# A vision block with top-k attention: three score tiles issued together, the embedding moved to slots 2 to 8, and the step loop written out

## The diff under test

In slot 0 TensorE now waits until every score tile of the step before has gone through its exponential, and scores tiles 0, 1 and 2 one after the other; before, it scored tile 0 there and tiles 1 and 2 in slot 1. The 28 embedding matmuls of a group lie in slots 2 to 8 instead of 0 to 7, and ScalarE's copy of the embedding is listed at slot 8 instead of 7. All 36 steps are written out on every engine with constant waits; there is no loop.

```diff
-    EMBED = (4, 4, 3, 3, 3, 3, 2, 2)
+    EMBED = (0, 0, 5, 5, 3, 3, 3, 3, 2)
...
         def all_steps(body, eng):
-            for k in range(6):
-                body(Step(k // 2, k % 2))
-            with eng.Fori(3, NG // 2 - 1) as half:
-                body(Step(half, 0))
-                body(Step(half, 1))
-            for k in range(NG - 2, NG + 4):
+            for k in range(NG + 4):
                 body(Step(k // 2, k % 2))
...
-                if t == 7 and s.runs(0):
+                if t == 8 and s.runs(0):
                     g = s.group(0)
                     act.wait_ge(embedded, g + 1)
...
-                    if q.valid and q.pair_starts:
-                        pe.wait_ge(exp_made, past(q.n - (1 if t == 1 else 2)))
+                    if q.valid and q.pair_starts and t != 1:
+                        pe.wait_ge(exp_made, past(q.n - 2))
                         if t == 0:
...
                         score(q)
                         if t:
                             score(s.tile(t + 1))
+                        else:
+                            pe.wait_ge(exp_made, past(q.n))
+                            score(s.tile(1))
+                            score(s.tile(2))
...
-                    if t < len(EMBED) and s.runs(0):
+                    if 2 <= t < len(EMBED) and s.runs(0):
                         g = s.group(0)
-                        if t == 0:
+                        if t == 2:
                             pe.wait_ge(x_loaded, 16 * G * SH * C * (g + 1))
```

## The program it belongs to

```python
tokens = jnp.einsum('bsd,hd->bsh', patches, W) + b
h = concat([cls_tok, concat([token, tokens]) + pos])          # 64 x 198 x 128
# attention on _layernorm(h), 8 heads of 16
attn = jnp.einsum('bhle,bhse->bhls', Q, K) / scale
k = min(int(FACTOR * math.log(L)), L)                         # 26
topv, top_idx = jax.lax.top_k(attn, k)
sm = jax.nn.softmax(topv, axis=-1)
attn_w = jnp.zeros_like(attn).at[bi, hi, li, top_idx].set(sm)
out = jnp.einsum('bhls,bhse->bhle', attn_w, V)
h = h + out.transpose(0, 2, 1, 3).reshape(B, L, d) @ Wo.T + bo
# experts on x = _layernorm(h), 16 experts
affinity = jax.nn.softmax(jnp.einsum('bsd,de->bse', x, gate_weight), axis=-1).transpose(0, 2, 1)
gating, index = jax.lax.top_k(affinity, 24)
h1 = jax.nn.gelu(jnp.einsum('bekd,edh->bekh', take(x, index), w1) + b1)
h = h + scatter_add(index, gating * (jnp.einsum('bekh,ehd->bekd', h1, w2) + b2))
```

## Baseline

| | |
|---|---|
| Median of 3 runs | 2421.53 us (2415.62 to 2426.02) |
| Profiled execution | 2429.64 us, span 2427.9 us |
| VectorE (DVE) busy | 2119.8 us, 87% |
| TensorE (PE) busy, matmuls | 2006.6 us, 83%, granted clock 0.852 |
| ScalarE (ACT) busy | 1566.7 us, 65% |
| GpSimd (POOL) busy | 958.3 us, 39% |
| DMA, mean rate | 47 GB/s |

### One profiled run, no edit

The page is one execution under the profiler, slowest core; times in us unless marked ns, Lnnn a source line. Parts: engine busy times, 40 slices in busy tenths (PEclk is TensorE's granted clock), DMA queues, the critical chain, the costliest instruction groups (busy, mean ns, idle before and its releaser), DMA issues. The chain is left out here.

```text
span 2427.9 us, 64166 instructions
## 1 busy us (share of the span) xinstructions
PE 2006.6 (83%) x13675; PEld 1643.6 (68%) x13675; DVE 2119.8 (87%) x10733; ACT 1566.7 (65%) x5484; POOL 958.3 (39%) x1731
## 2 busy tenths in 40 slices
PE   2576888888888889888888888898888888888888
PEld 2454676677767667766766777676677677667677
DVE  1699999998999999999999999998999989999930
ACT  1355776766767676676767666676766767676652
POOL 2132444433444443444444334344434434443441
PEclk9679889988998888898899888888988989898765
DMA  7643233444323434432244443224444313430000
GB/s 113 75 51 44 34 47 57 57 52 53 46 38 43 58 57 51 55 50 37 40 58 57 53 52 50 39 37 58 57 50 55 48 30 49 57 57 9 8 4 7
DMA packets 153187, 114.96 MB, mean 47 GB/s; under 512 B 13690, under 2 KB 148456, under 8 KB 152776
## 3 DMA queue, kind: packets, MB, share of 16 engines
q1 hardware_dynamic: 152776, 110.50, 34.1%
HBM read 90.98 MB, written 6.49 MB: 40 GB/s over the span
## 5 line engine op out<-in xcount | busy, mean ns | idle before, releaser
L645 DVE MATCH_REPLACE8 left<-top,left 128x198 f32<-128x198 f32 x2400 | 815.4, 346 | 2.8 <-issue 2.8
L582 POOL TENSOR_TENSOR prob<-left,ex 128x198 f32<-128x198 f32 x800 | 477.1, 609 | 773.1 <-DVE left L645 600.2
L632 DVE MAX8 top<-left 128x8 f32<-128x198 f32 x2400 | 739.9, 349 | 4.6 <-issue 2.8
L1264 PE MATMUL pT<-ident,prob 128*99 128x128 f32 x1600 | 375.6, 321 | 81.9 <-POOL prob L582 73.8
L963 ACT ACTIVATE nmax<-top 128x1 f32<-128x1 f32 x800 | 150.3, 200 | 435.4 <-DVE top L632 417.2
L970 ACT ACTIVATE ex<-pS,nmax 128x198 f32<-128x198 f32 x800 | 296.6, 423 | 177.9 <-DVE left L645 166.4
L632 DVE MAX8 top<-pS 128x8 f32<-128x198 f32 x800 | 251.8, 353 | 158.4 <-issue 122.5
L1264 PEld LDWEIGHTS pT<-ident,prob 128*99 128x99 f32 x1600 | 247.2, 189 | 201.2 <-issue 83.5
L1076 PE MATMUL pA<-tokWT,X 126*99 126x128 f32 (+1 forms) x1280 | 298.1, 370 | 33.9 <-ACT xn2T L941 30.2
L573 POOL TENSOR_SCALAR hotS<-tok_iota,slotv 96x198 f32<-96x198 f32 x256 | 264.6, 1034 | 117.4 <-issue 85.2
L1076 PEld LDWEIGHTS pA<-tokWT,X 126*99 126x99 f32 (+1 forms) x1280 | 271.3, 282 | 47.6 <-issue 44.8
(11 more groups left out here) (160 smaller groups left out, 3356.0 us busy)
## 6 DMA issues: line engine op xcount, KB each, us to landing
X<-in_x_dram SPq DMA_DIRECT2D x192, 150.1 KB
X<-in_x_dram SPq DMA_DIRECT2D x192, 149.3 KB
X<-in_x_dram SPq DMA_DIRECT2D x192, 148.5 KB
QM<-QT SPq DMA_DIRECT2D x256, 24.8 KB, 1.9
HR<-Hs SPq DMA_DIRECT2D x32, 198.0 KB
out_dram<-Y SPq DMA_DIRECT2D x32, 198.0 KB
PT<-in_L_tok_W_dram SPq DMA_DIRECT2D x1, 294.0 KB, 2.8
PT<-in_L_ffn_b_dram SPq DMA_DIRECT2D x6, 8.0 KB
```

The source lines that it names most:

```text
L582: pool.tensor_tensor(prob[:, q.buf, :], left[:, q.buf, :], ex[:, q.buf, :], ALU.mult) \
L632: dve.max(top[:, q.buf, 8 * r:8 * r + 8], src).then_inc(top_found[r], 1)
L645: dve.match_replace(left[:, q.buf, :], what, src, TAKEN).then_inc(taken[r], 1)
L1264: ins = pe.transpose(pT[m.bank][0:LC, at:at + 128], prob[:, m.buf, LC * c:LC * c + LC], ident[:, :])
```

## On the chip

Run time went down by 5.2%.

The changed kernel takes 2296.52 us (median of 4 runs, 2293.82 to 2299.05); the kernel before, measured beside it, 2423.78 us. The ratio is 0.9479 (95% interval 0.9451 to 0.9507): 127 us less. The profiled execution spans 2295.8 us.

What follows compares the result with a forecast made beforehand. The prediction took VectorE to bound the kernel: 2421.5 us less 129 us of idle time at the tops of steps gave a floor of 2292 us, and 10 us for hidden waits made 2302 us, range 2285 to 2345 us.

Steps and rivals of the forecast that it cites:

- VectorE sets the pace: Whole kernel: VectorE bounds it, idling almost only before a tile's first maximum, 158.4 us, 29.29 us of it the program's start.
- the 10 us: Whole kernel: 10 us left on top of the 2292 us floor for waits that the gaps had hidden.
- The scores of tiles 1 and 2 come late: Tops of steps: VectorE waits for these scores in every step, 2.90 us in the loop, 3.99 us where written out.
- The wait is the work that stands between: Tops of steps: TensorE issues tile 0 at 1050.26 us, embeds, runs experts, transposes; next scores start at 1054.89 us.
- The loop's jumps: Loop's jump back, every second step: VectorE waits 2.63 us before tile 0, eleven times, 29 us, gone when written out.
- Written-out code stalls no engine: Written-out steps at either end: no gap of 4 us a step beside the wait for scores.
- the other case: All steps: written-out code stalls the engines by more than 4 us each, ending slower at some 2450 us; chance 0.02.
- The embedding's end one slot later: Embedding and its copy, in the same unit of ScalarE: ending one slot later brings no new wait of size.

## Afterwards

### Why the prediction was right, and which term was mis-sized

The main cause of the 127 us: VectorE, which sets the pace, no longer waits at the tops of the steps. Its idle time in front of the first maximum of a tile, without the start of the program, fell from 129.1 to 9.3 us. Taken apart by runs, writing the loop out brought 14 us, and taking the embedding from in front of the scores of tiles 1 and 2 then brought about 110 us more.

1. *VectorE sets the pace, and the time falls by what is taken from that idle time.* Right. The prediction took 129 us off and gave 10 us back, an allowance for waits that the gaps had hidden: 2302 us. The run took 2296.52 us and kept 9.3 us of idle time there. That this is so near the 10 us is luck, since they were worked out from no row.

2. *The scores of tiles 1 and 2 come late because TensorE embeds ahead of them, and the change puts them in front.* Right. With the loop written out and the embedding still ahead of the scores the kernel took 2405.65 us, and VectorE stood for 110.2 us, nearly all of it in front of these tiles. Scoring the three tiles together brought 2295.36 us, moving the embedding alone 2294.44 us. So, with the loop written out, the two edits do the same thing twice. What counts is that the embedding, which waits for ScalarE's copy out of its PSUM tile, doesn't stand in front of the scores.

3. *The wait is the work that stands between: TensorE embeds, runs experts and transposes.* Only about half of it. TensorE first stood idle for ScalarE's copy, and at most tops its clock was low behind that. With the loop alone written out, one top had 2.13 us of idle time and then 0.50 of the clock (1.2 of 2.4 GHz): the experts took 1.78 instead of 0.99 us, the scores 1.53 instead of 0.84 us, and VectorE waited 4.03 us. At another top, behind 1.03 us, the clock stayed at 1.00 and the wait was 1.76 us. Ten matmuls of no use in that idle time made the written-out kernel 30 us faster, from a ratio of 0.9939 to 0.9814, and the scores at half clock went from 26 to 2 of 29 tops. The prediction's own line had the low clock in it: it read the start of these scores and not that they took 1.53 us. The Trainium skill, page "TensorE: Matmul & The Clock Gate", section "Part 1: The HAM clock gate (the "warmup" mystery)", says that the throttled clock is the default and that activity releases it. The added matmuls agree with that. What these runs don't give is a length of idle time that decides: at other tops of the same run 1.27 us left the clock at 1.00 and 1.13 us was followed by 0.50.

4. *The loop's jumps are a term of their own: eleven of 2.63 us, 29 us, to be added to the rest.* This is the term that was mis-sized. The gaps measure as read (30.3 us when the loop alone is kept), but the term isn't independent of the other. Writing out alone brought 14 us, as the score wait grew from 99.2 to 110.2 us. With the score wait gone, the loop costs 47 us, give or take 10 (2341.83 us with the loop): besides the 30.3 us, TensorE stands for up to 4.16 us at the jump, works on at half its clock, and brings the scores of the next two tiles late too, by up to 2.04 us. But over the run such late scores add only some 5.4 us, and VectorE's busy time is 3.8 us longer; the rest of the 47 us, some 4 us of it between the two profiled executions, stays open. The sum came out all the same, because all idle time in front of the maxima was taken off as one number from one row, and how it was divided didn't matter.

5. *Written-out code stalls no engine.* Right; the steps of the loop's old range have no gap of 2.6 us left. The 2450 us that the prediction named for the other case came from no sum: its 4 us a step would only have brought the kernel back to 2421 us. That the loop costs by the jump, and hardly by its computed waits, shows in a loop of four steps a pass: 2307.13 us with five jumps, whose gaps in front of tile 0 add up to 14.1 us.

6. *The embedding's end one slot later brings no new wait.* Right: no group of VectorE has gained idle time of size.

### What to carry to other kernels

In an engine's instruction list, work that must wait for another engine belongs behind the work that the engine that sets the pace needs next; here one such move, either of two, was worth about 110 us of 2406. Idle time of TensorE can cost twice, as time and as clock: look at the granted clock behind it before pricing the work that follows. The long loop body on several engines paid at each jump here, so try a longer pass first: a loop of four steps a pass came within 15 us of all 36 written out.

### What the runs showed of the hardware

- Work of no use made the kernel faster. With ten small matmuls a step in TensorE's idle time the scores behind it ran at half clock (1.53 us instead of 0.84) at 2 of 29 tops instead of 26, the mean granted clock of the profiled execution rose from 0.852 to 0.900, and the kernel went from a ratio of 0.9939 to 0.9814.
- A jump back to the top of the loop was dear: in the kernel before, VectorE stood for 2.58 to 3.01 us at each of the eleven, and for about the same with a pass twice as long (2.72 to 3.01 us). In the kernel before, five packets of the instruction queues moved in the 7 us around each jump (from 6 us ahead of VectorE's first maximum to 1 us behind it), three in the same 7 us at each of ten tops of the loop without a jump, and 411 in the span of 2428 us. That the engines wait for these is not shown. The Trainium skill, page "Advanced Engine Details and Errata", section "Control Flow Timing", gives about 51 ns for a branch and 108 ns for a compare and branch; the measurement is over twenty times that. The same page, section "ISA Cache", says that an engine's instruction cache has only two lines of 256 instructions, which no run here can show.
- After a jump TensorE kept half its clock for longer than it had stood: idle for 4.16 us until 1081.41 us, it was granted 0.50 up to 1092 us, while it worked nearly without a break (2.00 us busy in each window of 2 us from 1082 us on).
